# A deformable convolution with whitening: sampling in operations of 512 elements, and a pipeline order by rounds

**Profiler page.** One profiled execution on the slowest core, in us unless ns is written; L12 is line 12 of the kernel. 1 busy time (PEld: TensorE's weight loads), 2 busy tenths in 40 slices (PEclk: granted clock), 3 DMA queues, 4 the chain that ended last, 5 costly groups with the idle time before them and its releaser, 6 DMA issues.

```text
span 6925.0 us, 71293 instructions
## 1 busy us (share of the span) xinstructions
PE 4573.9 (66%) x17916; PEld 2997.6 (43%) x17916; DVE 4258.7 (61%) x8374; ACT 1105.9 (16%) x2723; POOL 4650.6 (67%) x4115
## 2 busy tenths in 40 slices
PE   5866666666667666666666666666666544447777
PEld 3544444444444444444444444444444333334222
DVE  6766666666666666666666666666655544445555
ACT  1211112111211121112111121112111111110000
POOL 0277777777777777777777777777777777760000
PEclk9988888888888888888888888888888766668999
DMA  8966667666666667667676676676666544446999
GB/s 269 297 227 230 223 224 234 230 222 232 230 225 226 227 221 234 225 230 231 224 232 224 219 235 232 224 234 200 214 198 210 159 136 137 136 153 251 421 421 416
DMA packets 1069691, 1612.55 MB, mean 233 GB/s; under 512 B 92080, under 2 KB 617008, under 8 KB 1067568
## 3 DMA queue, kind: packets, MB, share of 16 engines
q0 software_dynamic: 196608, 537.13, 24.2%
q10 hardware_dynamic: 632832, 536.91, 23.1%
q1 hardware_dynamic: 240176, 537.77, 21.3%
HBM read 1074.58 MB, written 536.87 MB: 233 GB/s over the span
## 4 chain that ended last, share of the span: by engine, by line
POOL 66%; issue 19%; DMA 9%; PE 3%; DVE 2%; POOLq 0%; ACT 0%; DVEq 0%; ACTq 0%; SPq 0%
POOL patch L836 66%; DMA out_dram<-vring 4%; DMA vring<-x 3%; DMA v<-vring 1%; PE psT L1088 1%; PE psA L937 0%; DVE vring L782 0%; PE psG L1088 0%; PE psI L1088 0%; PE psO L937 0%; DVE bst L406 0%; PE psI L952 0%; PE psA L890 0%; DVE vring L472 0%; PE psT L894 0%
## 5 line engine op out<-in xcount | busy, mean ns | idle before, releaser
L836 POOL DMA_INDIRECT patch<-v,index_now x4096 | 4644.7, 1134 | 1537.4 <-issue 1536.8
L566 DVE TENSOR_TENSOR patch<-patch,weight 128x2048 f32<-128x2048 f32 x512 | 1173.0, 2291 | 1988.4 <-DMA patch<-v,index_now 1936.1
L937 PE MATMUL psA<-wB,xa_mem 128*128 128x364 f32 x3824 | 1525.0, 540 | 65.1 <-DVE taps L484 57.6
L990 PE MATMUL psT<-ident,xr 128*128 128x128 f32 x2048 | 462.9, 402 | 1519.6 <-DVE xr L582 1508.9
L990 PEld LDWEIGHTS psT<-ident,xr 128*128 128x128 f32 x2048 | 373.4, 210 | 1724.0 <-DVE xr L582 1703.8
L937 PEld LDWEIGHTS psA<-wB,xa_mem 128*128 128x128 f32 x3824 | 801.9, 226 | 449.4 <-issue 137.7
L976 PE MATMUL psO<-sampT,wO_sb 128*128 128x512 f32 x2048 | 928.8, 596 | 0.9 <-ACT sampT L1123 0.9
L1140 ACT ACTIVATE x1T<-psT 128x512 f32<-128x512 f32 x512 | 302.2, 597 | 3179.4 <-PE psT L990 3169.2
L965 PE MATMUL psT<-ident,samp 128*128 128x128 f32 x2048 | 387.4, 317 | 467.2 <-DVE samp L573 460.8
L568 DVE TENSOR_TENSOR patch<-patch 128x1024 f32<-128x1024 f32 x512 | 627.1, 1225 | 17.5
L1005 PE MATMUL psG<-x1T 128*128 128x129 f32 x4096 | 614.0, 314 | 10.1 <-ACT x1T L1140 10.1
(11 more groups left out here) (197 smaller groups left out, 2839.3 us busy)
## 6 DMA issues: line engine op xcount, KB each, us to landing
v<-vring ACTq DMA_DIRECT2D x256, 1024.0 KB, 6.8
xa_mem<-x_dram SPq DMA_DIRECT2D x256, 512.0 KB, 8.4
xr<-x_dram SPq DMA_DIRECT2D x256, 512.0 KB, 6.4
x<-xr ACTq DMA_DIRECT2D x256, 512.0 KB, 3.0
xs_mem<-x_dram SPq DMA_DIRECT2D x224, 512.0 KB, 7.7
patch<-v,index_now POOLq DMA_INDIRECT x4096, 4.2
patch<-x SPq DMA_DIRECT2D x64, 1024.0 KB, 12.3
out_dram<-patch ACTq DMA_DIRECT2D x64, 1024.0 KB, 19.9
```

Of the source, the lines that this page charges most:

```text
L566: eng.tensor_tensor(v4, v4, w4, ALU.mult).then_inc(weighted, 1)
L836: eng.indirect_dma_start(out=patch[n][:, t, :], out_offset=None, in_=v2_flat[k], in_offset=bass.IndirectOffsetOnAxis(ap=index_now[n][:, t: ...
L937: mm = eng.matmul(conv_bank[wide][r][:, 0:NA], xa[j][:, c, r * W:(r + 1) * W], wB[:, c, :], start=(c == 0), stop=(c == CC - 1))
L990: mm = eng.transpose(psT[h][:, at:at + P], xr[j][:, c, row * W:(row + 1) * W], ident[:, :])
```

**Starting point.**

| quantity | before |
|---|---|
| median of 3 runs | 6920.73 us |
| profiled execution, its own time | 6926.74 us |
| its span in the trace | 6925.0 us |
| TensorE (PE) busy | 4573.9 us, 66% |
| VectorE (DVE) busy | 4258.7 us, 61% |
| ScalarE (ACT) busy | 1105.9 us, 16% |
| GpSimd (POOL) busy | 4650.6 us, 67% |
| mean granted TensorE clock | 0.833 of full speed |

**Computes.**

```python
# x: (8, 256, 128, 128) float32
def layer0(x):                                   # x = x + layer0(_gn(x)), _gn: group norm, 32 groups
    offsets = conv2d(x, offset_w, offset_b, 1)   # 3x3, 4 groups x 2
    mod = 1.0 + jnp.tanh(conv2d(x, mod_w, mod_b, 1))
    v = conv2d(x, kv_w, kv_b, 0)[:, C:]          # 1x1
    # px, py = pixel + offset; every pixel and group reads a 2x2 patch of v
    sampled = bilinear_sample(v, px, py) * mod
    return conv2d(sampled, out_w, out_b, 0)      # 1x1
def layer1(x):                                   # x = x + layer1(_gn(x))
    xg = (x - mean(x)).reshape(16, 16, M)        # M = 8*128*128
    cov = einsum('gim,gjm->gij', xg, xg) / M + 1e-4 * eye(16)
    return (cov ** -0.5 @ xg) * weight + bias
```

**Modification.** The multiplication by the weights is issued as four operations of 512 elements per partition instead of one of 2048, and the first addition as two of 512 instead of one of 1024; semaphores are still counted once per step. In every engine's order, samples are turned and convolved in the round (one block of the loop) after their own, and `x1` is turned and goes into the Gram matrix two rounds after. VectorE works on the two halves of a block one right after the other. The Gram accumulation opens and closes within a pair, so `gram_tail` and its last addition go. On SyncE the load of the residual's `x` moves by a round as well (not shown).

```diff
+SHORT = 2
...
-        gram_tail = sb("gram_tail", [P, B, CC, P + 1])
...
                 eng.wait_ge(got[n][h], (b * (PAIRS // 2) + q) * (NH * 16) + NH * 16)
                 mine = patch[n][:, h * NH:(h + 1) * NH, :]
                 v4 = mine.rearrange("p t (k e) -> p (t k) e", e=CG)
-                w4 = weight[:, bass.ds(((i * 2 + j) * 2 + h) * (NH * 4), NH * 4)].unsqueeze(2)\
-                    .to_broadcast([P, NH * 4, CG])
-                eng.tensor_tensor(v4, v4, w4, ALU.mult).then_inc(weighted, 1)
+                for t in range(0, NH, SHORT):
+                    w4 = weight[:, bass.ds((((i * 2 + j) * 2 + h) * NH + t) * 4, SHORT * 4)]\
+                        .unsqueeze(2).to_broadcast([P, SHORT * 4, CG])
+                    part = v4[:, t * 4:(t + SHORT) * 4, :]
+                    times = eng.tensor_tensor(part, part, w4, ALU.mult)
+                times.then_inc(weighted, 1)
                 eng.wait_ge(weighted, half)
-                eng.tensor_tensor(mine[:, :, 0:ENT], mine[:, :, 0:ENT], mine[:, :, ENT:PATCH],
-                                  ALU.add).then_inc(halved, 1)
+                for t in range(0, NH, NH // 2):
+                    near = mine[:, t:t + NH // 2, :]
+                    total = eng.tensor_tensor(near[:, :, 0:ENT], near[:, :, 0:ENT],
+                                              near[:, :, ENT:PATCH], ALU.add)
+                total.then_inc(halved, 1)
                 eng.wait_ge(halved, half)
...
-                eng.wait_ge(psG_full[0], b * PAIRS + i + 2)
-                eng.wait_ge(psG_free, b * NG + i + 1)
+                eng.wait_ge(psG_full[1], b * PAIRS + i + 2)
+                eng.wait_ge(psG_free, b * PAIRS + i + 1)
                 gb = gram[:, bass.ds(b, 1), :, :].rearrange("p a c n -> p (a c n)")
                 eng.tensor_tensor(gb, gb, psG[:, 0:CC * (P + 1)], ALU.add).then_inc(psG_free, 1)
...
                     for j in range(2):
+                        if ca is not None and not (prepare and j == 0):
+                            conv_out(ca, ci, 1 - m, j, (0, 1), g is None)
                         if g is not None:
                             sample(g, i, m, q, j, 0)
-                            if j == 1:
-                                residual(g, i, 0)
-                            elif not first:
-                                residual(g, i - 1, 1)
-                                gram_add(g, i - 1)
+                            sample(g, i, m, q, j, 1)
                         if s is not None and first and j == 0:
                             take_stats(s, 0, 0)
                             take_stats(s, 0, 1)
-                        if prepare and j == 0:
-                            if g is not None:
-                                sample(g, i, m, q, j, 1)
-                            prep(ca)
-                            conv_out(ca, ci, 1 - m, j, range(ROWS), g is None)
-                            continue
-                        if ca is not None:
-                            conv_out(ca, ci, 1 - m, j, (0, 1), g is None)
-                        if g is not None:
-                            sample(g, i, m, q, j, 1)
                         if s is not None and not last:
                             take_stats(s, i + 1, j)
-                        if ca is not None:
+                        if ca is not None and not (prepare and j == 0):
                             conv_out(ca, ci, 1 - m, j, (2, 3), g is None)
                         if a is not None and j == 1:
                             place(a, i, s is not None)
+                        if g is not None:
+                            if j == 1:
+                                residual(g, i, 0)
+                                if not first:
+                                    gram_add(g, i - 1)
+                            elif not first:
+                                residual(g, i - 1, 1)
+                        if prepare and j == 0:
+                            prep(ca)
+                            conv_out(ca, ci, 1 - m, j, range(ROWS), g is None)
...
-            step(eng.tensor_tensor(gram[:, :, :, :], gram[:, :, :, :], gram_tail[:, :, :, :],
-                                   ALU.add))
...
-                first, last = ends(i)[0] and j == 0, ends(i)[1] and j == 1
-                opens, closes = j == 1 or first, j == 0 or last
+                opens, closes = j == 0, j == 1
                 for h in range(2):
                     eng.wait_ge(psT_free[h], (b * PAIRS + i) * 4 + 2 * j + SAMP_FREE + 2)
                 if opens:
-                    eng.wait_ge(psG_free, b * NG + (1 if first else i + 2))
+                    eng.wait_ge(psG_free, b * PAIRS + i + 1)
...
+                        def twice_before(part):
+
+                            if not first:
+                                part(g, i - 1, j)
...
-                            before(out_conv)
-                            before(turn_x1)
-                            turn_samples(g, i, j, 0)
-                            before(gram_block)
-                            turn_samples(g, i, j, 1)
-                            prep(ca)
-                            conv(range(ROWS))
                         else:
-                            conv((0, 1))
-                            before(out_conv)
-                            before(turn_x1)
-                            conv((2,))
+                            alongside = not (prepare and j == 0)
+                            if alongside:
+                                conv((0, 1))
+                            twice_before(turn_x1)
+                            if alongside:
+                                conv((2,))
                             if a is not None and j == 1:
                                 offsets(a, i, m, s is not None)
-                            turn_samples(g, i, j, 0)
-                            conv((3,))
-                            turn_samples(g, i, j, 1)
-                            before(gram_block)
+                            if alongside:
+                                conv((3,))
+                            before(turn_samples)
+                            twice_before(gram_block)
+                            before(out_conv)
+                            if not alongside:
+                                prep(ca)
+                                conv(range(ROWS))
 
                 pairs(eng, pair)
                 if g is not None:
+                    turn_x1(g, PAIRS - 1, 0)
+                    turn_samples(g, PAIRS - 1, 1)
+                    gram_block(g, PAIRS - 1, 0)
...
-                        if g is not None:
-                            if j == 1:
-                                x1_store(g, i, 0)
-                                x1_out(g, i, 0)
-                            elif not first:
-                                x1_store(g, i - 1, 1)
-                                x1_out(g, i - 1, 1)
+                        if g is not None and not first:
+                            x1_store(g, i - 1, j)
                         if ca is not None and not (prepare and j == 0):
                             dup(ca, ci, j, (0, 1))
                         if g is not None:
-                            samples_out(g, i, j)
+                            if not first:
+                                x1_out(g, i - 1, j)
+                            if j == 1:
+                                samples_out(g, i, 0)
+                            elif not first:
+                                samples_out(g, i - 1, 1)
                         if prepare and j == 0:
                             root(ca)
                             dup(ca, ci, j, (0, 1))
```

More of the change, by code:

```diff
@@ L228, in conv_of @@
             return (s, 0) if ends(i)[1] else (a, i + 1)
-        NG = PAIRS + 1
         def offsets_use(b, q, more):
@@ L353, in pair @@
                             load_s(s, 0, 1)
-                        if g is not None:
-                            load_r(g, i, j)
                         if s is not None and not last:
                             load_s(s, i + 1, j)
+                        if g is not None:
+                            if j == 1:
+                                load_r(g, i, 0)
+                            elif not first:
+                                load_r(g, i - 1, 1)
                 pairs(eng, pair)
+                if g is not None:
+                    load_r(g, PAIRS - 1, 1)
             def first_conv():
@@ L662, in step @@
                 eng.wait_ge(wh_v, done)
-            eng.wait_ge(psG_free, B * NG + 1)
-            step(eng.tensor_tensor(gram[:, :, :, :], gram[:, :, :, :], gram_tail[:, :, :, :],
-                                   ALU.add))
+            eng.wait_ge(psG_free, B * PAIRS + 1)
             step(eng.tensor_copy(sums, gram[:, :, :, P:P + 1].rearrange("p b c n -> p c (b n)")))
@@ L956, in offsets, with turn_samples @@
                 mm.then_inc(psI_full, 1)
-            def turn_samples(b, i, j, h):
```

(41 more changed lines are left out.)

**Predicted.** The prediction took GpSimd's gathers to bound the kernel through all eight images. Cutting their excess from 1.47 to 0.92 us per half block, 0.55 × 512 = 280 us, gave 6640 us, range 6470 to 6910.

**Effect.** The changed kernel took 6315.93 us in the median (6311.71 to 6324.14, four runs) against 6920.89 us of the kernel before.

What follows compares the result with a forecast made beforehand.

Steps and rivals of the forecast that it cites:

- GpSimd bounds the kernel through all images: GpSimd's 4096 gathers, busy 4644.7 us, were said to bound all eight images, waiting neither for indices nor for buffers.
- a new order gives nothing by itself: Reordering work on the other engines was said to give GpSimd nothing by itself; only the gather can be shortened.
- the gathers' excess is a lockout: Gathers were said to need something VectorE holds until its operation ends: 754 us over 0.95 us each, 1.47 us per weighting.
- 0.92 us of remaining wait for each half block: Excess expected per half block after the split, instead of 1.47 us: a gain of 0.55 × 512 = 280 us.
- The addition of 1024 elements: Sampling's first addition: excess about 0.6 us per half if only weightings lock out, 1.04 us if all seven operations do.
- The way to a slower kernel: Four weightings without waits leave GpSimd no opening; lockout grows to as much as 2.77 us, 245 us more, 7165 us; slower 0.14.
- the new order makes chains looser: The new order was said to make the chains of VectorE and TensorE looser; no size given.
- their shares left room: VectorE's and TensorE's busy shares, 61% and 66%, were said to leave room for the faster rate of gathers.
- The removed last addition: The tail addition that the change removes was said to be worth a few microseconds.

Runs made afterwards that it cites:

- the run with the reduction: Kernel after with the weighting in 16 operations of 128 elements and both additions replaced by one reduction over the four corners: 6999.76 us, ratio 1.0127.

**Why the prediction was wrong: the way was right, the size was not.**

**The main cause of the outcome.** A gather of GpSimd asks, 0.13 us after its start, for something that a VectorE operation with two inputs in SBUF holds. Kept waiting, the 4096 gathers lost 754 us before the change and 119 us after it; the difference, 634 us, less 23 us of longer idle time between them (19 us of it new waits for indices), is within 1 us the gain in the span, 612.5 us. With the split of the operations alone, in the old order, the kernel took 6321.2 us; with the new order alone, 6919.8 us.

**That GpSimd bounds the kernel through all images, and that a new order gives nothing by itself:** right, as the two runs just told show.

**That the gathers' excess is a lockout (a gather waits until an operation of VectorE has ended):** right. All 509 gathers that asked more than 0.2 us after the start of a weighting of 2048 elements waited, and each to its end within 0.01 us. A reduction of the same length and buffer, with one input in SBUF in the weighting's place (the samples are then unweighted), kept none of 894, and the kernel took 6322.4 us. Nor is it the writing: the residual's addition, which writes 512 elements but takes one of its two tensors from PSUM, where TensorE leaves its results, kept none of 257 in the kernel before. The Trainium skill states it, on the page "SBUF — State Buffer", section "Who interferes with whom": a VectorE instruction with two inputs in SBUF contends with a GpSimd instruction that reads SBUF, and the one that comes later waits until the first is done. The trace agrees, with 2.47 us for a gather that met a weighting against 0.95 us. The same section infers that such a two-input operation doesn't stall a DMA, since generating descriptors needs another interface. These gathers, which take their indices from SBUF, were held all the same; whether the reading of the indices or the descriptors waited, no run here shows.

**The step that failed: 0.92 us of remaining wait for each half block, 471 us in all.** It was taken from between 0.6 and 1.04 us, with up to three gathers each waiting half of the operation that they meet, 0.35 us. Measured were 119 us / 512 = 0.23 us. In 423 of the 512 half blocks one gather waited more than 0.06 us for a weighting, 0.24 us in the mean, and in none did two. A gather that follows one that has waited doesn't ask at a random time. The first is let go at the end of one operation, and the next one asks 1.25 us later (0.82 us that the first still takes, 0.30 us of gap, 0.13 us of the next); two operations of 512 elements start 1.21 us apart, so this falls into an opening, a time of about 0.1 us around the start of an operation in which a gather gets in. Of the 423 that followed, 134 asked 0.13 us into another weighting, 289 asked 0.02 us into the first addition, and none waited more than 0.06 us.

That it is this step and not shortness alone shows in other sizes. With operations of 768 and of 256 elements all of the gathers that followed (735 and 914) waited again, and the excess was 330 and 242 us (6509 and 6446 us). With 1024 elements most of them passed too (414 of 458); there the excess of 203 us (6387 us) is the longer first wait, 0.47 us in the mean.

**The addition of 1024 elements,** taken as one that might or might not lock out, does: split weightings with that addition left whole cost 53 us (6368.5 us). In the kernel before it kept nobody, because the gather let go at the weighting's end asked again just as the addition ended.

**The way to a slower kernel,** that operations with no wait between them leave no opening: wrong for 512 elements, where 220 gathers passed between two of them, but there is such a thing: with 16 operations of 128 a gather waited to the end of the sixteenth, the excess was 574 us and the kernel took 6769 us.

**That the new order makes chains looser:** it made GpSimd wait 19 us for indices at the beginning of images, where the old order waited 0.6 us. It was not shown to help anywhere: with the split, the old order kept up as well, with TensorE and VectorE busy for 71% and 70% of the span, so that their shares left room, as the prediction had it. The removed last addition, taken to be worth a few microseconds, took 2.31 us in the kernel before; the stretch behind the last gather became 1 us shorter (733 to 732 us).

**What to carry to other kernels.**

When an engine that bounds a kernel shows two durations for one instruction, find the other engine's operation at whose end the long ones end; what counts is whether that operation can be cut where the waiting one asks next. The best piece is then neither the longest nor the shortest. Here the waiting engine asks again 1.25 us after it was let go, and with pieces of 512 or 1024 elements that falls into an opening; the shorter of these left less to wait for. With pieces of 768 and 256 it misses the opening and both did worse, and pieces of 128 lost most of the gain. Try two changes that come together one at a time: here one gave everything and the other nothing.

**What the runs showed of the hardware that was not expected.**

- Between VectorE operations of 512 elements that follow each other without a wait, GpSimd gets in from the end of one (0.08 us into the record of the next) to some 0.15 to 0.18 us into that record: of 220 gathers that asked 0.075 to 0.15 us into a record none waited.
- In a run of 16 operations of 128 elements, which start 0.20 us apart, a gather that missed an opening of one of the first four got in within 0.15 us in 91 of 94 cases (in the run with the reduction, as what follows). From about the sixth on about half still passed at once, 91 of the 179 that asked in the seventh, but one that didn't mostly waited for the end of all 16, 1.8 us in the mean for those in the seventh. Why it isn't let in at the next opening there was not tried.
- A reduction of 2048 elements that steps by 64 elements, to 512 sums, took 3.67 us; one of 2048 in a row, to 32 sums, 2.29 us. The Trainium skill, page "SBUF — State Buffer", section "Door 1: The DMA port swizzle (why `[64,N]` ≈ `[32,N]`)", has SBUF in lines of 16 bytes and a penalty for every access that goes to a new line; no run here separates the step from the number of sums.
